# A second top-16 search over 128 sums of a head instead of 256, and one bf16 lookup for both of its sides

## The chip, the cores and the metric

The kernel runs on one core of one Trainium2 chip. The metric is device time in microseconds (us) of one launch, input to output. Its median of three runs is 3105.2 us (3104.71 to 3106.36).

## The reference

Four layers work on 2048 rows of 128 numbers, each adding to its input: a graph attention over a 2048 x 2048 adjacency, a feed-forward layer with product keys, a second graph layer and a router with 32 experts. The change lies in the product keys:

```python
sim = jnp.einsum('pbnhd,pkhd->pbnhk', q, pk_keys)       # two sides, 8 heads, 128 keys
scores, idx = jax.lax.top_k(sim, PK_TOPK)               # the 16 best keys of each side
idx0 = idx[0]
idx1 = idx[1] * NUM_KEYS
index = (idx0[..., :, None] + idx1[..., None, :])       # 16 x 16 pairs of a head
score = (scores[0][..., :, None] + scores[1][..., None, :])
final_scores, pk_idx = jax.lax.top_k(score, FINAL_TOPK) # the 16 best pairs
final_indices = jnp.take_along_axis(index, pk_idx, axis=-1)
final_scores = jax.nn.softmax(final_scores, axis=-1)
k = jnp.einsum('bnhk,bnhkd->bnhd', kv_scores, keys_table[ind])
v = jnp.einsum('bnhk,bnhkd->bnhd', kv_scores, values_table[ind])
```

For each row and head 16 pairs are picked. They name 16 rows of a table of 131072 rows, and these are summed with softmax weights to a key and a value for an attention.

## The kernel before

The 2048 rows are 16 tiles of 128. A written plan (`plan_steps`) lists the items that every engine goes through in the same order: `graph` (graph attention of a tile), `step`, `own` (a tile's attention to itself) and `end`. A tile has four steps. A step does two heads of each of several things at once: the pick for a later tile, a graph head for another, and the attention of two heads of the present tile over all earlier tiles, which grows from tile to tile. Engines meet only at semaphores, and each works through its own instructions in order.

GpSimd issues the gathers (L753): 128 for each tile, each 128 table rows of 256 numbers, into a ring of four slots with four gathers each. A gather into a slot waits until TensorE has used that slot's former rows (semaphore `rows_used`), and a tile's first gather waits for its indices (`idx_ready`). TensorE sums the rows with their weights (`sum_pair`, L804), at places that the plan sets between its attention matmuls; the plan calls each such place a fetch.

A pick is VectorE's. In `pick_keys` (L1410 to L1428) it takes the 16 best of 128 keys for two heads and two sides: MAX8 finds eight, MATCH_REPLACE8 strikes them out, FIND_INDEX8 finds their places, and MAX8 and FIND_INDEX8 take the next eight. Then it forms the 256 sums of a head (L1423, into `cand`, which lies over `sims`). In `pick_pairs` (L1433 to L1446) the same search runs over these sums; its last operation gives the score differences `top_d`. ScalarE takes their exponential (L1193) and, behind that in its order, copies row sums and transposed probabilities (L1065) for TensorE's values (L832). In `pick_rows` (L1452 to L1469) the place of a sum is split into two ranks, and each is looked up among 16: compare with 0 to 15 (L1457), multiply by the key numbers (L1462), add up (L1467). `pick_weights` makes the softmax. In between VectorE takes the maxima of the attention scores (`row_max`, L1399), the first head's ahead of `pick_keys` and the second's after `pick_pairs`. After four steps the codes of a tile are complete (L1653); TensorE turns them, ScalarE writes them as indices (L1217), and the gathers of that tile can begin.

The first four picks come before any gather. From then on the gathers of a tile run beside the picks of the next one. The last tile's gathers run beside no pick. Sixty of the 64 picks thus lie beside gathers.

Of the kernel before, what the change touches and what calls it, by code (L numbers as in the profile page):

```python
# [7 lines left out]
BF16 = mybir.dt.bfloat16  # L8
# [3 lines left out]
AX = mybir.AxisListType.X  # L12
P = 128
# [74 lines left out]
def build_network(nc, x, adj, W, WT, a, gamma, beta, WqpkT, pkT, Wq, kv_table, Wo, Hv,  # L88
# [4 lines left out]
    H, K = 8, 16  # L93
# [49 lines left out]
    with ExitStack() as ctx:  # L143
        def sb(name, shape, dt=F32):
            return ctx.enter_context(nc.sbuf_tensor(name, shape, dt))
# [31 lines left out]
        sims = sb("sims", [P, 4, P])  # L177
        scratch = sb("scratch", [P, 512])
        cand = sims[:, :, :].rearrange("p (e a) n -> p e (a n)", e=2)
# [15 lines left out]
        code_tile = sb("code_tile", [P, P])  # L195
        head_base = sb("head_base", [P, P])
        best = sb("best", [P, 2, 2, K])
        place = sb("place", [P, 2, 2, K], U32)
        placef = sb("placef", [P, 2, 2, K])
# [4 lines left out]
        key0 = sb("key0", [P, 2, K])  # L204
        key1 = sb("key1", [P, 2, K])
# [3 lines left out]
        iota16 = sb("iota16", [P, K])  # L209
# [75 lines left out]
        rposf = placef[:, :, :, :].rearrange("p a b k -> p (a b k)")[:, 0:32].rearrange("p (j k) -> p j k", j=4)  # L285
# [425 lines left out]
        def _(pool):  # L711
# [30 lines left out]
            pool.tensor_copy(iota16[:, :], iota_i[:, 0:K])  # L742
# [499 lines left out]
        def _(dve):  # L1242
# [162 lines left out]
            def pick_keys(p):  # L1405
# [16 lines left out]
                for e in range(2):  # L1422
                    dve.tensor_tensor(  # L1423
                        cand[:, e, :].rearrange("p (i j) -> p i j", j=K),
                        best[:, e, 0, :].rearrange("p (i o) -> p i o", o=1).to_broadcast([P, K, K]),
                        best[:, e, 1, :].rearrange("p (o j) -> p o j", o=1).to_broadcast([P, K, K]), ALU.add)
                dve.drain()
                dve.tensor_copy(placef[:, :, :, :], place[:, :, :, :])  # L1428

            def pick_pairs(p):  # L1430
                rest = lambda e: scratch[:, e * K * K:(e + 1) * K * K]
# [18 lines left out]
            def pick_rows(p):  # L1450
                s = p % STEPS
                dve.tensor_scalar(pos_hi[:, :, :], pos[:, :, :], 4, None, ALU.logical_shift_right)  # L1452
                dve.tensor_scalar(pos_lo[:, :, :], pos[:, :, :], K - 1, None, ALU.bitwise_and)
                dve.drain()
                for side, (where, key) in enumerate(((pos_hi, key0), (pos_lo, key1))):
                    hit = scratch[:, :].rearrange("p (n j) -> p n j", j=K)
                    dve.tensor_tensor(  # L1457
                        hit, where[:, :, :].rearrange("p e (n o) -> p (e n) o", o=1).to_broadcast([P, 2 * K, K]),
                        iota16[:, :].rearrange("p (o j) -> p o j", o=1).to_broadcast([P, 2 * K, K]), ALU.is_equal)
                    dve.drain()  # L1460
                    hit4 = scratch[:, :].rearrange("p (e n j) -> p e n j", e=2, j=K)
                    dve.tensor_tensor(  # L1462
                        hit4, hit4,
                        placef[:, :, side, :].rearrange("p e (o j) -> p e o j", o=1).to_broadcast([P, 2, K, K]),
                        ALU.mult)
                    dve.drain()
                    dve.reduce_sum(key[:, :, :].rearrange("p e n -> p (e n)"), hit, AX)  # L1467
                    dve.drain()
                dve.scalar_tensor_tensor(code_tile[:, s * 2 * K:(s + 1) * 2 * K],  # L1469
                                         key1[:, :, :].rearrange("p e n -> p (e n)"), float(P),  # L1470
                                         key0[:, :, :].rearrange("p e n -> p (e n)"), ALU.mult, ALU.add)
# [242 lines left out]
```

## Time and profile before

| what | value |
|---|---|
| median of three runs | 3105.2 us |
| span of the profiled execution | 3106.0 us |
| TensorE matmul busy | 2111.2 us (68%) |
| VectorE busy | 1779.8 us (57%) |
| GpSimd busy | 2006.6 us (65%) |
| ScalarE busy | 1054.6 us (34%) |
| chain that ended last | GpSimd 36%, TensorE 24%, VectorE 15%, issue 14% |

The profile is of one execution, whose own time is the 3106.0 us of its span, 0.8 us above the median and within the three runs. Busy time is a sum over stages that are limited by different engines. "issue" is time in which an engine waited for nothing that the profile shows; between gathers it is the steady pause of GpSimd. In the chain of waits an engine that is named did the work, or was late, at that moment; the rest of its busy time lies beside it.

### The profile page before, as it was taken

How to read it: one execution, taken by the hardware profiler on the slowest of the kernel's cores; microseconds unless marked ns; L12 is line 12 of the kernel's file. 1: busy time of each engine (PE TensorE's matmuls, PEld its weight loads, DVE VectorE, ACT ScalarE, POOL GpSimd, SP SyncE). 2: the span in 40 equal slices, each digit the busy share in tenths (PEclk: the TensorE clock that was granted, in tenths of full speed). 3: DMA queues.
4: the chain of work that ended last, by engine and by line, in shares of the span. 5: the costliest groups of instructions: out<-in, count | busy, mean ns of one | idle time of the engine just before them, and what ended most of it. 6: DMA issues, size and time to landing. Idle time of an engine off the chain costs nothing.

```text
span 3106.0 us, 41551 instructions
## 1 busy us (share of the span) xinstructions
PE 2111.2 (68%) x13498; PEld 1404.6 (45%) x13498; DVE 1779.8 (57%) x6330; ACT 1054.6 (34%) x2091; POOL 2006.6 (65%) x2075
## 2 busy tenths in 40 slices
PE   6265565657565666668676868686877867585788
PEld 4144343435343434445454545454555545353443
DVE  3737564646565665747475657566565746345741
ACT  3133232323232333334242434343444423232642
POOL 0066777777777777777777777777777777775000
PEclk8678686767687888879797989898898989797899
DMA  2023434343434444443434343434334343453310
GB/s 60 16 83 114 134 112 138 111 137 114 137 114 121 126 124 126 123 127 111 141 110 140 112 138 107 141 104 134 106 103 124 101 123 103 125 166 99 132 38 7
DMA packets 172568, 348.17 MB, mean 112 GB/s; under 512 B 38816, under 2 KB 93760, under 8 KB 170176
## 3 DMA queue, kind: packets, MB, share of 16 engines
q0 software_dynamic: 98304, 268.57, 30.2%
q1 hardware_dynamic: 71408, 71.71, 7.4%
q10 hardware_dynamic: 2640, 5.24, 0.5%
q8 instruction: 108, 1.77, 0.2%
q14 instruction: 108, 0.88, 0.1%
HBM read 333.83 MB, written 11.53 MB: 111 GB/s over the span
## 4 chain that ended last, share of the span: by engine, by line
POOL 36%; PE 24%; DVE 15%; issue 14%; ACT 6%; DMA 2%; DVEq 2%; SPq 0%; ACTq 0%; POOLq 0%
POOL ring L753 36%; PE acc L832 7%; PE wide L958 3%; PE turn L823 3%; DMA ring<-in_kv_table,idxT 2%; DVE kv L1349 2%; PE acc L421 2%; PE rowsum L804 1%; ACT att_p L1120 1%; ACT att_p L1184 1%; ACT pt_sb L1065 1%; DVE pos L1444 1%; DVE scratch L1436 1%; PE wide L461 1%; PE wide L454 1%
## 5 line engine op out<-in xcount | busy, mean ns | idle before, releaser
L753 POOL DMA_INDIRECT ring<-in_kv_table,idxT x2048 | 1999.0, 976 | 836.4 <-issue 607.7
L832 PE MATMUL acc<-kv,pt_sb 128*128 128x128 f32 x3968 | 596.7, 304 | 111.9 <-ACT pt_sb L1065 111.8
L804 PE MATMUL rowsum<-ring,w_block 128*32 128x256 f32 x4096 | 352.5, 444 | 446.8 <-DMA ring<-in_kv_table,idxT 443.2
L832 PEld LDWEIGHTS acc<-kv,pt_sb 128*128 128x128 f32 x3968 | 539.7, 213 | 160.2 <-ACT pt_sb L1065 160.0
L1065 ACT ACTIVATE pt_sb<-turn 128x512 f32<-128x512 f32 (+3 forms) x544 | 291.3, 559 | 351.1 <-PE turn L823 349.3
L804 PEld LDWEIGHTS rowsum<-ring,w_block 128*32 128x32 f32 x4096 | 100.4, 117 | 662.2 <-DMA ring<-in_kv_table,idxT 497.3
L958 PE MATMUL wide<-kv,qT 128*128 128x512 f32 (+3 forms) x576 | 258.1, 582 | 102.0 <-DVE gs L1349 87.2
L1349 DVE CUSTOM_DVE_ANT_0 kv<-wide,att_p 128x2048 f32<-128x2048 f32 x56 | 128.3, 2292 | 206.1 <-ACT att_p L1120 200.3
L823 PE MATMUL turn<-ident,att_p 128*128 128x128 f32 x960 | 162.7, 305 | 85.4 <-ACT kv L1082 64.9
L958 PEld LDWEIGHTS wide<-kv,qT 128*128 128x128 f32 x576 | 108.4, 205 | 226.2 <-issue 225.3
L1072 ACT ACTIVATE sums_sb<-rowsum 128x256 f32<-128x256 f32 x128 | 48.9, 382 | 453.8 <-PE rowsum L804 453.7
L823 PE MATMUL turn<-ident,kv 128*128 128x128 f32 x1024 | 170.1, 307 | 26.4 <-ACT kv L1082 16.9
L823 PEld LDWEIGHTS turn<-ident,att_p 128*128 128x128 f32 x960 | 123.7, 156 | 117.5 <-ACT kv L1082 78.4
L1120 ACT ACTIVATE att_p<-wide,src 128x2048 f32<-128x2048 f32 x56 | 110.1, 1966 | 185.5 <-PE wide L896 185.5
L1399 DVE TENSOR_REDUCE own_r<-wide 128x1 f32<-128x1024 f32 x112 | 103.6, 955 | 111.8 <-PE wide L958 109.2
L1133 ACT ACTIVATE kv<-kv,gs 128x2048 f32<-128x2048 f32 x64 | 128.0, 2001 | 108.6 <-DVE gs L1352 108.6
L1193 ACT ACTIVATE top_e<-top_d 128x32 f32<-128x32 f32 x64 | 14.7, 229 | 435.2 <-DVE top_d L1446 435.2
L823 PEld LDWEIGHTS turn<-ident,kv 128*128 128x128 f32 x1024 | 135.4, 159 | 56.9 <-issue 37.5
L1184 ACT ACTIVATE att_p<-wide,att_nm 128x1024 f32<-128x1024 f32 (+7 forms) x176 | 147.2, 843 | 4.6 <-DVE att_nm L1403 4.1
L1332 DVE TENSOR_TENSOR w_block<-wT,row_head 128x128 f32<-128x128 f32 x128 | 37.1, 291 | 154.0 <-PE rowsum L804 148.6
L1374 DVE TENSOR_SCALAR g_out<-acc,gs 128x32 f32<-128x32 f32 x64 | 16.1, 251 | 161.5 <-PE acc L832 159.2
L895 PE MATMUL wide<-kv,identb 128*128 128x512 bf16 x224 | 94.5, 422 | 1.4 <-DVE kv L1657 1.4
(256 smaller groups left out, 3237.0 us busy)
## 6 DMA issues: line engine op xcount, KB each, us to landing
ring<-in_kv_table,idxT POOLq DMA_INDIRECT x2048
kv<-in_adj SPq DMA_DIRECT2D x27, 1024.0 KB, 5.3
wq_pair<-in_Wq SPq DMA_DIRECT2D x64, 128.0 KB
v_dram<-sums_sb SPq DMA_DIRECT2D x128, 64.0 KB
kv<-v_dram SPq DMA_DIRECT2D x16, 512.0 KB, 3.9
att_p<-in_Wo SPq DMA_DIRECT2D x16, 512.0 KB, 5.3
kv<-in_adj ACTq DMA_DIRECT2D x5, 1024.0 KB, 7.4
x_dram<-x SPq DMA_DIRECT2D x17, 64.0 KB
```

The lines of the kernel that those rows point to most:

```text
L753: pool.indirect_dma_start(ring[:, slot, i, :], None, kv_table, bass.IndirectOffsetOnAxis(idxT[:, r % 2, u:u + 1], 0))\
L804: mm = pe.matmul(rowsum[32 * k:32 * k + 32, 0:ROW], w_block[:, at:at + 32], ring[:, slot, k, :], start=(tk == 0), stop=(tk == 3))
L823: mm = pe.transpose(turn[q % 2][:, b * P:(b + 1) * P], probs[:, col:col + P], ident[:, :])
L832: mm = pe.matmul(dst, pt_sb[:, q % 2, b * P:(b + 1) * P], rhs(4 * q + b), start=(q + b == 0), stop=(q == len(widths) - 1 and b == widths[q ...
L895: pe.matmul(wide[:, cols], identb[:, :], edge_hide[:, cols], start=True, stop=False)
L958: mm = pe.matmul(wide[:, c * 512:c * 512 + w * P], qT[:, h, :], kv[:, 4 * c:4 * c + w, h * P:(h + 1) * P], start=True, stop=True)
L1065: act.activation(pt_sb[:, q % 2, 0:w * P], turn[q % 2][:, 0:w * P], ACT.Copy).then_inc(copied, 1)
L1120: act.activation(bent, wide[:, 0:N], ACT.Relu, bias=src4[:, m // STEPS, m % STEPS:m % STEPS + 1], scale=4.0).then_inc(gat_bent, 1)
L1133: act.activation(probs, probs, ACT.Exp, bias=gs[:, s, 1:2], scale=SLOPE, accum_out=gs[:, s, 2:3]).then_inc(gat_exp, 1)
L1184: act.activation(att_p[:, lo:hi], wide[:, lo:hi], ACT.Exp, bias=att_nm[:, h:h + 1], accum_out=att_part[:, i, h:h + 1]).then_inc(p_made, 1)
L1349: dve.tensor_tensor_reduce(probs, wide[:, 0:N], bent, 1.0, -3e38, ALU.add, ALU.max, gs[:, s, 0:1]).then_inc(dst_used, 1)
L1399: dve.reduce_max(own_r[:, i:i + 1], wide[:, lo:hi], AX)
```

## The change

The 16 best of 256 sums of two sorted lists can lie only where rank i of one side and rank j of the other are small together. The changed kernel forms 128 sums of a head: ranks 0 to 6 of the first side with all 16 of the second (112), rank 7 with ranks 0 to 7 (8), and ranks 8 to 15 with rank 0 (8). The search of the second stage runs over these 128. A place below 120 splits into the two ranks as before; from 120 on it stands for rank 8 to 15 of the first side and rank 0 of the second, which three small operations on `pos_far` correct. The key numbers are kept in bf16 (`placeb`; they are below 128), and the lookup of both sides is one compare, one multiplication and one sum over 4 x 16 x 16 = 1024 bf16 elements in the place of three operations for each side over 512 fp32 elements.

```diff
-        cand = sims[:, :, :].rearrange("p (e a) n -> p e (a n)", e=2)
+        ROWS = K // 2
+        cand = sims[:, :, :].rearrange("p (e a) n -> p e a n", e=2)[:, :, 0, :]
+        hits = scratch[:, :].bitcast(BF16)
...
-                for e in range(2):
-                    dve.tensor_tensor(
-                        cand[:, e, :].rearrange("p (i j) -> p i j", j=K),
-                        best[:, e, 0, :].rearrange("p (i o) -> p i o", o=1).to_broadcast([P, K, K]),
-                        best[:, e, 1, :].rearrange("p (o j) -> p o j", o=1).to_broadcast([P, K, K]), ALU.add)
-                dve.drain()
-                dve.tensor_copy(placef[:, :, :, :], place[:, :, :, :])
+                first = best[:, :, 0, :]
+                second = best[:, :, 1, :]
+                dve.tensor_tensor(
+                    cand[:, :, 0:(ROWS - 1) * K].rearrange("p e (i j) -> p e i j", j=K),
+                    first[:, :, 0:ROWS - 1].rearrange("p e (i o) -> p e i o", o=1).to_broadcast([P, 2, ROWS - 1, K]),
+                    second.rearrange("p e (o j) -> p e o j", o=1).to_broadcast([P, 2, ROWS - 1, K]), ALU.add)
+                dve.tensor_tensor(cand[:, :, (ROWS - 1) * K:(ROWS - 1) * K + ROWS],
+                                  first[:, :, ROWS - 1:ROWS].to_broadcast([P, 2, ROWS]), second[:, :, 0:ROWS], ALU.add)
+                dve.tensor_tensor(cand[:, :, ROWS * K - ROWS:ROWS * K], first[:, :, ROWS:K],
+                                  second[:, :, 0:1].to_broadcast([P, 2, ROWS]), ALU.add)
+                dve.drain()
+                dve.tensor_copy(placeb[:, :, :, :], place[:, :, :, :])
...
-                rest = lambda e: scratch[:, e * K * K:(e + 1) * K * K]
+                rest = lambda e: scratch[:, e * P:(e + 1) * P]
...
-                for side, (where, key) in enumerate(((pos_hi, key0), (pos_lo, key1))):
-                    hit = scratch[:, :].rearrange("p (n j) -> p n j", j=K)
-                    dve.tensor_tensor(
-                        hit, where[:, :, :].rearrange("p e (n o) -> p (e n) o", o=1).to_broadcast([P, 2 * K, K]),
-                        iota16[:, :].rearrange("p (o j) -> p o j", o=1).to_broadcast([P, 2 * K, K]), ALU.is_equal)
...
+                dve.scalar_tensor_tensor(pos_far, pos[:, :, :], float(ROWS * K - ROWS), pos_lo[:, :, :],
+                                         ALU.is_ge, ALU.mult)
+                dve.drain()
+                dve.tensor_tensor(ranks[:, :, 0, :], pos_hi[:, :, :], pos_far, ALU.max)
+                dve.tensor_tensor(ranks[:, :, 1, :], pos_lo[:, :, :], pos_far, ALU.subtract)
+                dve.drain()
+                hit = hits.rearrange("p (g n j) -> p g n j", g=4, j=K)
+                dve.tensor_tensor(
+                    hit.rearrange("p g n j -> p (g n) j"),
+                    ranks[:, :, :, :].rearrange("p e c (n o) -> p (e c n) o", o=1).to_broadcast([P, 4 * K, K]),
+                    iota16b[:, :].rearrange("p (o j) -> p o j", o=1).to_broadcast([P, 4 * K, K]), ALU.is_equal)
+                dve.drain()
+                dve.tensor_tensor(
+                    hit, hit,
+                    placeb[:, :, :, :].rearrange("p e c (o j) -> p (e c) o j", o=1).to_broadcast([P, 4, K, K]),
+                    ALU.mult)
+                dve.drain()
+                dve.reduce_sum(keys[:, :, :, :].rearrange("p e c n -> p (e c n)"),
+                               hit.rearrange("p g n j -> p (g n) j"), AX)
+                dve.drain()
+                dve.scalar_tensor_tensor(code_tile[:, s * 2 * K:(s + 1) * 2 * K].rearrange("p (e n) -> p e n", e=2),
+                                         keys[:, :, 1, :], float(P), keys[:, :, 0, :], ALU.mult, ALU.add)
```

The lookup on VectorE in the first pick of the kernel before, from the split of the place to the codes:

```order
L1452 TENSOR_SCALAR pos_hi<-pos 128x32
L1453 TENSOR_SCALAR pos_lo<-pos 128x32
L1457 TENSOR_TENSOR scratch<-pos_hi,iota 128x512
L1462 TENSOR_TENSOR scratch<-scratch,placef 128x512
L1467 TENSOR_REDUCE key<-scratch 128x32
L1457 TENSOR_TENSOR scratch<-pos_lo,iota 128x512
L1462 TENSOR_TENSOR scratch<-scratch,placef 128x512
L1467 TENSOR_REDUCE key<-scratch 128x32
L1469 SCALAR_TENSOR_TENSOR code_tile<-key 128x32
```

The same place in the changed kernel, whose lines are its own (`keys` in the third row is the view `pos_far`):

```order
L1460 TENSOR_SCALAR pos_hi<-pos 128x32
L1461 TENSOR_SCALAR pos_lo<-pos 128x32
L1463 SCALAR_TENSOR_TENSOR keys<-pos,pos_lo 128x2x16
L1466 TENSOR_TENSOR ranks<-pos_hi,keys 128x2x16
L1467 TENSOR_TENSOR ranks<-pos_lo,keys 128x2x16
L1470 TENSOR_TENSOR scratch<-ranks,iota16b 128x1024
L1475 TENSOR_TENSOR scratch<-scratch,placeb 128x1024
L1480 TENSOR_REDUCE keys<-scratch 128x64
L1483 SCALAR_TENSOR_TENSOR code_tile<-keys 128x32
```

Two passes of three operations became one pass with twice the elements, behind three operations of 32 elements. The number of instructions from the split to the codes stays nine, and nothing around them changes its place on VectorE or on another engine.

## Rows read from the trace of the kernel before

**Rows 1.** Groups by line: busy us, mean ns, idle before, its releasers.
```profile
L753 POOL DMA_INDIRECT ring<-in_kv_table,idxT x2048 | 1999.0, 976 | 836.4 <-issue 607.7 <-ACT idxT L1217 165.4 <-PE rowsum L804 63.3
```

**Rows 2.** Line L753: min/median/max ns, first and last start; waits.
```profile
L753 POOL DMA_INDIRECT ring<-in_kv_table,idxT x2048: 940/946/2230, 171.7 to 2840.1; - x187
...
  PE rowsum L804: 63.3, 52
```

**Rows 3.** Stretches: length, busy PE, PEld, DVE, ACT, POOL, clock, DMA.
```profile
103.70:169.90 66.20, 6.22 (x6) 1.50 (x6) 60.01 (x257) 2.97 (x8) 0.00 (x0) 0.50 0.00 0
...
513.00:675.80 162.80, 101.00 (x643) 64.78 (x643) 93.90 (x358) 47.54 (x104) 123.78 (x128) 0.73 0.43 125
2155.80:2329.50 173.70, 136.41 (x915) 94.12 (x915) 106.95 (x375) 68.16 (x136) 124.52 (x129) 0.87 0.39 111
2841.70:3106.00 264.30, 206.97 (x729) 109.28 (x729) 120.87 (x300) 106.98 (x172) 2.28 (x4) 0.89 0.20 61
```

**Rows 4.** Chain that ended last, at the first gather: start us, us, what.
```profile
168.99 0.19 DVE code_tile L1469
...
171.73 1.12 POOL ring L753
```

**Rows 5.** GpSimd's waits (us, times, longest): 1820-2672, 1820-1987, 2503-2672 us.
```profile
POOL ring L753 <- PE rowsum L804: 39.5, 19, 5.3
POOL ring L753 <- PE rowsum L804: 3.4, 4, 1.9
POOL ring L753 <- PE rowsum L804: 7.8, 5, 5.3
```

**Rows 6.** Timeline, tile from 2156 us: start, us, instruction [idle before].
```profile
2207.28 0.23 ACT L1193 ACTIVATE top_e<-top_d 128x32 f32<-128x32 f32 x1 [6.80 <-DVE top_d L1446]
...
2208.32 1.16 PE L832 MATMUL acc<-kv,pt_sb 128*128 128x128 f32 x8 [2.00 <-ACT pt_sb L1065]
...
2209.88 0.69 DVE L1457 TENSOR_TENSOR scratch<-pos_hi,iota 128x512 f32<-128x512 uint32 x1
...
2209.99 1.39 POOL L753 DMA_INDIRECT ring<-in_kv_table,idxT  x1 [0.30 <-issue]
...
2211.69 0.95 POOL L753 DMA_INDIRECT ring<-in_kv_table,idxT  x1 [0.30 <-issue]
...
2212.17 0.69 DVE L1457 TENSOR_TENSOR scratch<-pos_lo,iota 128x512 f32<-128x512 uint32 x1
...
2221.07 0.94 POOL L753 DMA_INDIRECT ring<-in_kv_table,idxT  x1 [4.69 <-PE rowsum L804]
...
2255.39 0.94 POOL L753 DMA_INDIRECT ring<-in_kv_table,idxT  x1 [4.16 <-PE rowsum L804]
...
2288.09 0.94 POOL L753 DMA_INDIRECT ring<-in_kv_table,idxT  x1 [2.26 <-PE rowsum L804]
```

**Rows 7.** VectorE's groups by line, whole span, in the columns of rows 1.
```profile
L1462 DVE TENSOR_TENSOR scratch<-scratch,placef 128x512 f32<-128x512 f32 x128 | 89.5, 699 | 9.9 <-issue 0.4
...
L1467 DVE TENSOR_REDUCE key<-scratch 128x32 f32<-128x512 f32 x128 | 87.8, 686 | 9.7 <-issue 0.4
...
L1415 DVE FIND_INDEX8 place<-best,sims 128x8 uint32<-128x128 f32 x256 | 68.3, 285 | 0.0
...
L1410 DVE MAX8 best<-sims 128x8 f32<-128x128 f32 x256 | 55.2, 278 | 5.4 <-ACT sims L1170 5.4
...
L1438 DVE FIND_INDEX8 pos<-top,sims 128x8 uint32<-128x256 f32 x128 | 52.0, 419 | 0.0
...
L1433 DVE MAX8 top<-sims 128x8 f32<-128x256 f32 x128 | 47.6, 414 | 0.0
...
L1457 DVE TENSOR_TENSOR scratch<-pos_hi,iota 128x512 f32<-128x512 uint32 x64 | 44.3, 693 | 5.7 <-issue 1.2
...
L1657 DVE TENSOR_SCALAR kv<-kv 128x2048 bf16<-128x2048 f32 x15 | 18.5, 1236 | 0.1
...
L1521 DVE TENSOR_TENSOR o_sb<-o_sb,own_a 128x1024 f32<-128x1024 f32 x15 | 18.5, 1231 | 1.1
```

More of the change, by code:

```diff
@@ L198, in build_network @@
         place = sb("place", [P, 2, 2, K], U32)
-        placef = sb("placef", [P, 2, 2, K])
         top = sb("top", [P, 2, K])
@@ L203, in build_network @@
         pos_lo = sb("pos_lo", [P, 2, K], U32)
-        key0 = sb("key0", [P, 2, K])
-        key1 = sb("key1", [P, 2, K])
+        ranks = sb("ranks", [P, 2, 2, K], BF16)
+        placeb = sb("placeb", [P, 2, 2, K], BF16)
+        iota16b = sb("iota16b", [P, K], BF16)
+        keys = sb("keys", [P, 2, 2, K])
+        pos_far = keys[:, :, 0, :]
         top_d = sb("top_d", [P, 2, K])
@@ L208, in build_network @@
         top_s = sb("top_s", [P, 2, 2])
-        iota16 = sb("iota16", [P, K])
         iota32 = sb("iota32", [P, E])
@@ L284, in build_network @@
         rpos = place[:, :, :, :].rearrange("p a b k -> p (a b k)")[:, 0:32].rearrange("p (j k) -> p j k", j=4)
-        rposf = placef[:, :, :, :].rearrange("p a b k -> p (a b k)")[:, 0:32].rearrange("p (j k) -> p j k", j=4)
+        rposf = placeb[:, :, :, :].rearrange("p a b k -> p (a b k)")[:, 0:32].rearrange("p (j k) -> p j k", j=4)
         wide = ctx.enter_context(nc.psum_tensor("wide", [P, 2048], F32))
@@ L741, in _ @@
                                base=-64, pattern=[[-1, GH], [0, P]], channel_multiplier=1)
-            pool.tensor_copy(iota16[:, :], iota_i[:, 0:K])
+            pool.tensor_copy(iota16b[:, :], iota_i[:, 0:K])
             pool.tensor_copy(iota32[:, :], iota_i[:, 0:E]).then_inc(c_ident, 1)
@@ L1454, in pick_rows @@
                 dve.drain()
-                for side, (where, key) in enumerate(((pos_hi, key0), (pos_lo, key1))):
-                    hit = scratch[:, :].rearrange("p (n j) -> p n j", j=K)
-                    dve.tensor_tensor(
-                        hit, where[:, :, :].rearrange("p e (n o) -> p (e n) o", o=1).to_broadcast([P, 2 * K, K]),
-                        iota16[:, :].rearrange("p (o j) -> p o j", o=1).to_broadcast([P, 2 * K, K]), ALU.is_equal)
-                    dve.drain()
[L1461 to L1468, printed above, removed]
@@ L1469, in pick_rows @@
-                dve.scalar_tensor_tensor(code_tile[:, s * 2 * K:(s + 1) * 2 * K],
-                                         key1[:, :, :].rearrange("p e n -> p (e n)"), float(P),
-                                         key0[:, :, :].rearrange("p e n -> p (e n)"), ALU.mult, ALU.add)
+                dve.scalar_tensor_tensor(pos_far, pos[:, :, :], float(ROWS * K - ROWS), pos_lo[:, :, :],
+                                         ALU.is_ge, ALU.mult)
+                dve.drain()
+                dve.tensor_tensor(ranks[:, :, 0, :], pos_hi[:, :, :], pos_far, ALU.max)
```

## The prediction

> **What bounds the kernel now.** I read the GpSimd queue first, because the page's chain of waits spends more on it than on any other engine. One line of it, the row gathers, holds 2048 instructions from 171.7 to 2840.1 us, most of them 946 ns long [rows 1, 2]. They follow each other with 0.30 us between [rows 6], so a gather costs 1.25 us and the 128 gathers of a tile 160 us. In the whole span GpSimd waited for TensorE 63.3 us in 52 waits, of which the usual 0.30 us each (15.6) is no loss: 47.7 us are. It waited for ScalarE's indices 165.4 us, all of it ahead of the first tile [rows 1]. So the span is three pieces: 171.7 us until the first gather, some 2670 us of gathers, 264 us of tail without one [rows 3]. VectorE's picking counts only where it moves one of these.
>
> Second, the stretches. The 66.2 us ahead of the first gather are VectorE's alone: 60.0 us busy, TensorE 6.2 [rows 3]. The chain of waits runs through the four picks there without a break; the last codes are written at 169.0 and the first gather starts at 171.73 [rows 4]. In a middle tile (162.8 us) VectorE is busy 93.9 us and GpSimd goes at its own pace; a faster pick buys nothing there. A late tile (173.7 us) is longer because GpSimd is held by TensorE.
>
> Third, who holds TensorE there. From 1820 to 2672 us GpSimd waited for the row sums 39.5 us in 19 waits [rows 5], so 33.8 us above the usual gap. In the tile from 2156 us these are three waits, of 4.69, 4.16 and 2.26 us, one behind each step of picking. In the first of these steps ScalarE stood 6.80 us for VectorE's score differences, the last thing that the second pick stage makes, and the matmul behind its copy started 2.00 us late [rows 6]. So there the second pick stage is in the path, while the lookups after it are not: VectorE does them while TensorE multiplies.
>
> **The second stage.** MAX8 goes from 414 to 278 ns and FIND_INDEX8 from 419 to 285, as the same instructions over 256 sums and over 128 keys show [rows 7]. For each of its two heads a pick holds two of both, and one MATCH_REPLACE8, which streams the same elements and is taken at 134 as well: 2 x (2 x 136 + 3 x 134) = 1.35 us. The sums themselves: two additions of 256 become one of 224 and two of 16, half the elements and one instruction more. The slope is 1.06 ns an element (136 ns for 128 in MAX8), so 256 fewer give 0.27; the third instruction takes back some 0.10. That leaves 0.17 us.
>
> **The lookups.** Operations of 693, 699 and 686 ns, each twice, make 4.16 us; with six pauses of 0.076 (9.7 us over 128) 4.61 us. In their place stand three over 1024 bf16 elements, and three small ones that correct the rank. No row has two bf16 operands. The upper bound is the 1231 ns of a multiplication of 1024 fp32 pairs; the lower is 0.69, a factor of two that the trace shows only where one fp32 operand is read and bf16 written (2048 elements in 1236 ns) [rows 7]. For the compare and the sum I take 1.23: they are nearest to the fp32 rows, since the compare repeats one rank sixteen times and the sum is a reduction. For the multiplication I take the middle, 0.96. So 3.42 and three pauses of 0.08 make 3.66. The small ones cost 0.19 each by the row of a 32-element operation [rows 4], the last two overlapping, with their pauses 0.62. Sum 4.28, saving 0.33; with 1.23 thrice it is 0.06, with 0.69 thrice 1.68.
>
> The Trainium skill, "Vector Engine (DVE) Microarchitecture Reference", section 5.1, says that a two-source op on 16-bit operands runs two elements a cycle, but at one a cycle where one element is read 16 times over, as in the compare, and it lists no faster mode for a reduction. By it the three would take an estimated 1.23, 0.69 and 1.23, and the end would lie 1 us lower; no row of this trace shows it.
>
> **What reaches the end.** Ahead of the first gather all of it counts: 4 x (1.35 + 0.17 + 0.33) = 7.4 us. Behind it, only the late waits. A wait after the n-th step of a tile has n picks ahead of it since GpSimd was last ahead, so it may lose n times the part in the path: 1.35, and 0.17 more where the sums were in it; I take 1.4. In the tile shown, the lag adds up as 4.69, 8.85 and 11.11, less 0.30 a wait 4.4, 8.2 and 10.2; less 1.4, 2.8 and 4.2 it becomes at most 6.0. So this tile gets 4.2 back. The five late tiles lost 2.2, 6.1, 10.2, 9.0 and 6.3, the first and the last of them by 3.4 us in 4 waits and 7.8 in 5 [rows 5]; by the same reckoning they get back about 2.2, 4.2, 4.2, 5.1 and 2.8, which is 18.5. The 13.9 us that are left of the 47.7 lie ahead of these tiles, nearly all in the first one, beside graph work without a pick; they stay. With 0.7 for 1.4 (TensorE bound by something else after half the gain) it is 10; with 2.0, the whole gap of [rows 6], 24.
>
> **What the gathers pay.** The mean gather is 976 ns, the median 946 [rows 1, 2]: 2048 x 30 ns = 61 us of stretching. The cause stands in [rows 6]: the compare ran from 2209.88 to 2210.57, the gather that started inside it, at 2209.99, took 1.39 us and ended 0.81 behind the compare. The compare at 2212.17 began 0.48 inside a gather and cost it nothing. So an operation with two SBUF operands that already runs when a gather starts holds it until its end, less the 0.14 that the gather does without. At random phase an operation of length L costs (L - 0.14)^2 / (2 x 1.25): 0.122 us for 0.69, so 0.49 for the four of a pick, and 0.475 for one of 1.23. The multiplication behind it is then over (0.08 + 0.96 = 1.04) before the next gather starts (0.81 + 0.30 = 1.11). So 0.49 becomes 0.50 over the 60 picks beside gathers: +1 us, and the shorter additions give about 1 back. Zero, but this term is the one that can turn.
>
> The Trainium skill, "SBUF — State Buffer", section "Who interferes with whom", says that a two-input VectorE op contends with GpSimd only where GpSimd reads, and infers that descriptor generation is not stalled by it. The gather of 1.39 us disagrees and decides; by the page this term would be zero in every case, and the two rivals below that rest on it would fall to 15 us less gain and to no loss.
>
> **Sum.** 7.4 + 18.5 + 0 = 25.9, from 3106.0 of the profiled execution: 3080.1. That execution lies 0.8 above the median of the runs, 3105.2, so 3079.
>
> **Rivals.** (a) All three lookup operations run at two elements a cycle. For it: 16-bit operands throughout. Against it: the repeated rank, and a reduction that shows 686 ns for 512. Then a pick saves 1.35 + 0.17 + 1.68 = 3.2, four save 12.8; two short operations hold gathers 0.24 a pick, 15 us less; with 18.5 and 1 for the additions that is 47: 3058. Chance 0.12.
>
> (b) The late waits stay, because TensorE is late for another reason as soon as the pick is shorter (its rate in attention, or ScalarE's copies, which also stand in the late steps). For it: TensorE is busy 136 of 173.7 us there [rows 3]. Against it: the 2.00 us that it stands at just this place. What is left is the 7.4: 3098. Chance 0.12.
>
> (c) Slower: the compare, nearly as long as a gather's 1.25 us, is met by a gather in every pick, since the step is itself started by gathers and may come at a fixed phase. The hold is then up to 1.09 against 0.49. In the some 40 picks where GpSimd never waits that adds 24 us; in the 20 late ones 12 more, out of the 18.5. 24 - 7.4 - 6.5 = +10: 3115. It decides from a mean hold of about 0.9 a pick on. For it: one compare ran already as the gather started; against it: two compares of one pick stand at different phases, -0.11 and +0.48. Chance 0.04.
>
> (d) The forecast, with the lookups anywhere between 0.06 and 0.6 saved and the waits between 10 and 24 us: 3070 to 3090. Chance 0.72.
>
> **Numbers.** About 0.2%, 6 us, is what a measurement of this kernel can tell from no change. (d) and (a) are faster, (b) is split evenly between faster and the same, (c) is slower: 0.90, 0.06, 0.04. The range takes in (d) with most of (a) and leaves out the worse half of (b) and (c): 3060 to 3092.
>
> **What would show it.** The first gather starts at 164 us instead of 171.7. The five late tiles' waits for the row sums sum to 15 instead of 34 us, and middle tiles still take 162 to 165. The mean gather stays within 970 to 980 ns. Instructions of the second stage read 278 to 285 ns. ScalarE's wait of 6.80 is some 1.4 shorter, and the 2.00 of TensorE likewise. The forecast is wrong if gathers stretch to a mean above 985, if late tiles keep their 170 us and more, or if the compare takes more than 1.3 us.

## The result and the profile after

The changed kernel takes 3068.7 us (median of four runs, 3066.7 to 3070.5) against 3105.8 of the kernel before (3104.7 to 3107.9) on the same chip. The ratio is 0.9876, with an interval of 0.9864 to 0.9888, so some 37 us or 1.2% are gained. The forecast was 3079 with a range of 3060 to 3092.

The two profiled executions have spans of 3106.0 and 3067.1 us, a difference of 38.9. A span is some 1.8 us shorter than the time of its run (3067.1 of 3068.9), so the execution profiled before took about 3107.8 us and lay 2.6 above the median that the prediction started from, not 0.8. The forecast's 25.9 us of gain are not touched by that. Of the profiled executions below, those with picks 1 to 4 and 5 to 8 changed lie 11.8 and 8.9 us above their medians, the others within 3 us. The page of the changed kernel has these lines on busy time and on the chain of waits:

```profile
PE 2092.3 (68%) x13498; PEld 1378.0 (45%) x13498; DVE 1648.2 (54%) x6394; ACT 1054.8 (34%) x2091; POOL 2005.9 (65%) x2075
...
POOL 49%; PE 18%; issue 17%; DVE 9%; ACT 4%; DMA 2%; DVEq 1%; SPq 0%; ACTq 0%; POOLq 0%
```

VectorE is busy 132 us less, 1648 instead of 1780, and less than a third of it reached the end. The chain now lies on GpSimd for 49% of the span, where it was 36%, and on VectorE for 9% instead of 15%. What GpSimd itself says of the gathers answers [rows 1, 2]: busy us, mean ns, idle time before them by releaser, then the least, median and longest duration with the first and last start.

```profile
L756 POOL DMA_INDIRECT ring<-in_kv_table,idxT x2048 | 1998.4, 976 | 798.2 <-issue 614.7 <-ACT idxT L1220 155.5 <-PE rowsum L807 28.0
...
L756 POOL DMA_INDIRECT ring<-in_kv_table,idxT x2048: 940/946/2230, 161.8 to 2800.7; - x187
...
  PE rowsum L807: 28.0, 29
```

The gathers cost what they cost, 976 ns in the mean and 946 in the median. They start at 161.8 instead of 171.7 us, and GpSimd waits 28.0 us in 29 waits for TensorE instead of 63.3 in 52. These two differences, the waits net of the 0.30 us that each would have lasted anyway, are 9.9 and 28.4, together 38.3 of the 38.9. The stretches behind it, in the columns of [rows 3] (the four picks, a middle tile, the tail), and the waits of the five late tiles and of the first tile. Rows 3 begins the four picks 0.7 us ahead of the first MAX8; the line here and the table below begin with it.

```profile
103.06:159.96 56.90, 6.23 (x6) 1.50 (x6) 51.76 (x260) 2.37 (x7) 0.00 (x0) 0.50 0.00 0
497.90:661.10 163.20, 100.22 (x643) 63.10 (x643) 85.43 (x362) 47.65 (x104) 124.18 (x129) 0.73 0.43 125
2802.90:3067.10 264.20, 207.07 (x729) 109.44 (x729) 121.93 (x302) 106.92 (x172) 2.30 (x4) 0.89 0.19 61
```

```profile
POOL ring L756 <- PE rowsum L807: 12.2, 12, 2.9
...
POOL ring L756 <- PE rowsum L807: 10.5, 7, 3.0
```

The tail did not move (264.2 against 264.3), nor did a middle tile beyond a microsecond (163.2 against 162.8). Against [rows 5], the late tiles' 39.5 us in 19 waits became 12.2 in 12. The first tile, whose waits rows 5 does not hold, had 15.5 us in 7 before and has 10.5 in 7 now:

```profile
POOL ring L753 <- PE rowsum L804: 15.5, 7, 4.1
```

Account by pieces, worked out from the starts and ends of all gathers (waits net of the usual gap; "holds" is what the gathers took above 946 ns):

| piece | before | after | difference | predicted |
|---|---|---|---|---|
| four picks ahead of the first gather | 65.5 | 56.9 | -8.6 | -7.4 |
| start of the first pick | 104.4 | 103.1 | -1.3 | 0 |
| waits in the first tile | 13.4 | 8.3 | -5.1 | 0 |
| waits in the five late tiles, and in the last | 33.7 | 8.5 + 2.3 | -22.9 | -18.5 |
| holds of gathers | 61.6 | 61.0 | -0.6 | 0 |

The rest is 0.4 us in small pieces.

### The profile page after: what moved, and what is told of

It reads as the page before. It is cut to its first block, busy times and chain, and to the rows that moved or that the text cites. A ratio compares the mean times of both kernels' runs of the same rounds, so it can differ in the third digit from the quotient of the medians.

```text
span 3067.1 us, 41551 instructions
## 1 busy us (share of the span) xinstructions
PE 2092.3 (68%) x13498; PEld 1378.0 (45%) x13498; DVE 1648.2 (54%) x6394; ACT 1054.8 (34%) x2091; POOL 2005.9 (65%) x2075
## 4 chain that ended last, share of the span: by engine, by line
POOL 49%; PE 18%; issue 17%; DVE 9%; ACT 4%; DMA 2%; DVEq 1%; SPq 0%; ACTq 0%; POOLq 0%
POOL ring L756 49%; PE acc L835 4%; PE wide L961 2%; PE turn L826 2%; PE acc L424 2%; DMA ring<-in_kv_table,idxT 2%; DVE kv L1352 1%; PE rowsum L807 1%; PE wide L457 1%; PE wide L464 1%; ACT att_p L1123 1%; ACT pt_sb L1068 1%; ACT att_p L1187 1%; PE acc L876 1%; PE turn L418 0%
## 5 line engine op out<-in xcount | busy, mean ns | idle before, releaser
L756 POOL DMA_INDIRECT ring<-in_kv_table,idxT x2048 | 1998.4, 976 | 798.2 <-issue 614.7
L807 PE MATMUL rowsum<-ring,w_block 128*32 128x256 f32 x4096 | 366.1, 456 | 514.0 <-DMA ring<-in_kv_table,idxT 510.2
L835 PE MATMUL acc<-kv,pt_sb 128*128 128x128 f32 x3968 | 572.2, 296 | 77.6 <-ACT pt_sb L1068 77.5
L835 PEld LDWEIGHTS acc<-kv,pt_sb 128*128 128x128 f32 x3968 | 518.0, 205 | 122.2 <-ACT pt_sb L1068 122.0
L826 PE MATMUL turn<-ident,kv 128*128 128x128 f32 x1024 | 185.1, 326 | 24.2 <-ACT kv L1085 15.2
L826 PE MATMUL turn<-ident,att_p 128*128 128x128 f32 x960 | 148.1, 286 | 53.4 <-ACT kv L1085 29.9
L826 PEld LDWEIGHTS turn<-ident,kv 128*128 128x128 f32 x1024 | 148.4, 171 | 59.1 <-issue 40.8
L826 PEld LDWEIGHTS turn<-ident,att_p 128*128 128x128 f32 x960 | 111.7, 145 | 86.0 <-ACT kv L1085 43.8
```

What stands on the lines that cost most here:

```text
L756: pool.indirect_dma_start(ring[:, slot, i, :], None, kv_table, bass.IndirectOffsetOnAxis(idxT[:, r % 2, u:u + 1], 0))\
L807: mm = pe.matmul(rowsum[32 * k:32 * k + 32, 0:ROW], w_block[:, at:at + 32], ring[:, slot, k, :], start=(tk == 0), stop=(tk == 3))
L826: mm = pe.transpose(turn[q % 2][:, b * P:(b + 1) * P], probs[:, col:col + P], ident[:, :])
L835: mm = pe.matmul(dst, pt_sb[:, q % 2, b * P:(b + 1) * P], rhs(4 * q + b), start=(q + b == 0), stop=(q == len(widths) - 1 and b == widths[q ...
```

## The experiments

The theory that went in: the gain is made of three places (start, first tile, late tiles), the picks 9 to 44 count for nothing, and in the late tiles only the search is in the path. The rival was that VectorE's time counts wherever there are picks. The first four runs use both versions of the pick and differ only in which picks are the changed ones.

### The change in one place at a time

```diff
+            def is_new(p):
+                return p < STEPS
...
-                    pick_keys(p)
+                    (pick_keys if is_new(p) else pick_keys_old)(p)
...
-                    pick_pairs(p)
+                    (pick_pairs if is_new(p) else pick_pairs_old)(p)
...
-                    pick_rows(p)
+                    (pick_rows if is_new(p) else pick_rows_old)(p)
```

The condition is `p < STEPS` in the first run, `STEPS <= p < 2 * STEPS` in the second, `2 * STEPS <= p < 44` in the third and `p >= 44` in the fourth.

The first four picks:

> Only the four picks ahead of the first gather are the changed ones; the other 60 are those of the kernel before. Theory (three separate places: the start, the waits of GpSimd beside steps with a pick, nothing in the middle): the start alone gives 4 x 2.15 = 8.6 us, so -9 us within 3, first gather at 162 to 164 us. Rival (a shorter start is taken back, because the first tile's gathers then wait for graph work): 0 to -3 us.

Picks 5 to 8:

> Only the four picks beside the first tile's gathers (the 5th to 8th) are the changed ones. Theory from the trace of the changed kernel: three of the first tile's waits stand 24 us apart, one to a step with a pick, and lose 1.35 to 2.4 us each: -5 us within 3. By the prediction on record these waits stay: 0 us.

Picks 9 to 44:

> Only the 9th to 44th pick are the changed ones: those beside tiles in which GpSimd never waits. Theory: 0 us within 4 (only the phase of the gathers' holds can move it). Rival (VectorE's saving counts in every tile, about 37/64 us for a pick): -21 us.

The last twenty picks:

> Only the last 20 picks, beside the five late tiles, are the changed ones. Theory: the late waits fall from 34 us to 9 to 15, so -19 to -25 us. By the arithmetic on record -18.5. If the faster late tiles of the changed kernel came from a TensorE clock that merely happened to be higher, the gain is under 15 us.

| changed picks | median us | ratio to before | interval | against 3104.1 |
|---|---|---|---|---|
| 1 to 4 | 3096.2 | 0.997 | 0.996 to 0.9981 | -8 |
| 5 to 8 | 3098.7 | 0.9978 | 0.9968 to 0.9989 | -5 |
| 9 to 44 | 3104.7 | 1.0 | 0.9988 to 1.0012 | +1 |
| 45 to 64 | 3081.9 | 0.9925 | 0.9909 to 0.9941 | -22 |

The four sum to -35, against -37 of the whole. The rival fell: thirty-six shorter picks in the middle are worth nothing. The prediction's record left out the second line: it gave the first tile's waits no part in the gain. Had the late tiles been shorter only because TensorE's clock happened to be higher, the fourth run was expected to gain under 15 us; it gained 22. In its profile the late tiles' waits are 17.5 us in 14, near the changed kernel's 12.2 in 12, while the third run keeps 36.5 in 18:

```profile
POOL ring L763 <- PE rowsum L814: 17.5, 14, 3.3
...
POOL ring L763 <- PE rowsum L814: 36.5, 18, 4.7
```

The profiled executions of the first four also settle the 1.3 us of an earlier start. VectorE's first pick began at 104.2, 104.2, 104.1 and 101.1 us in them, and no pick stands ahead of it. So it is scatter of the execution, not gain.

### Search and lookup apart

The search alone keeps the 128 sums and the three small operations on `pos_far`, and takes back the six fp32 operations:

```diff
-                hit = hits.rearrange("p (g n j) -> p g n j", g=4, j=K)
...
+                for side, (where, key) in enumerate(((pos_hi, key0), (pos_lo, key1))):
+                    hit = scratch[:, :].rearrange("p (n j) -> p n j", j=K)
+                    dve.tensor_tensor(
+                        hit, where[:, :, :].rearrange("p e (n o) -> p (e n) o", o=1).to_broadcast([P, 2 * K, K]),
+                        iota16[:, :].rearrange("p (o j) -> p o j", o=1).to_broadcast([P, 2 * K, K]), ALU.is_equal)
...
```

> The search over 128 sums with the lookup of the kernel before (six fp32 operations), behind the three small corrections of the ranks. Theory: the start gives 4 x (1.52 - 0.6) = 3.7 us, the waits of first and late tiles go as in the changed kernel (28 us), the holds of gathers stay those of before: -28 to -35 us. Rival (half of the gain is the lookup's): about -18 us.

The lookup alone searches 256 sums and then uses the merged bf16 lookup, with two copies of the ranks to bf16 in the place of the three corrections:

```diff
-                dve.scalar_tensor_tensor(pos_far, pos[:, :, :], float(ROWS * K - ROWS), pos_lo[:, :, :],
-                                         ALU.is_ge, ALU.mult)
...
+                dve.tensor_copy(ranks[:, :, 0, :], pos_hi[:, :, :])
+                dve.tensor_copy(ranks[:, :, 1, :], pos_lo[:, :, :])
```

> The search over 256 sums as before, with the merged bf16 lookup of both sides. Theory: the lookup is in the path only at the start, 4 x 0.9 = 3.6 us; holds as before within 4: 0 to -7 us. Rival: about -18 us.

The search alone took 3068.8 us, ratio 0.9876 (0.9856 to 0.9896): as much as the whole change, and more than either theory gave it. The lookup alone took 3099.5, ratio 0.9982 (0.9969 to 0.9995), a gain of 7. The late tiles' waits tell why the search is the larger part; first the search alone, then the lookup alone:

```profile
POOL ring L759 <- PE rowsum L810: 14.9, 15, 3.0
...
POOL ring L757 <- PE rowsum L808: 41.3, 20, 6.0
```

With 128 sums the waits fall to 14.9 us, with 256 they stay at 41.3, whatever the lookup. So in the late tiles the search is in the path and the lookup is not, as predicted. Ahead of the first gather both count: VectorE's four picks take 65.8 us before, 61.9 with the search alone, 61.9 with the lookup alone and 57.2 with both (from the first MAX8 to the end of the codes). In the first tile the net waits, in the same order, are 13.4, 13.9, 8.6 and 8.3: there they fell with the lookup only. So the run with the search alone is worse than the whole by 4.6 us at the start and 5.6 in the first tile, and yet has the same time, because its gathers paid less:

```profile
L759 POOL DMA_INDIRECT ring<-in_kv_table,idxT x2048 | 1986.5, 970 | 810.1 <-issue 612.1 <-ACT idxT L1223 160.1 <-PE rowsum L810 38.0
```

1986.5 us in the place of 1998.4 are 12 less. Sorted by the operation that was running as a held gather started, the changed kernel's compares hold gathers for 34.2 us in all. The old compares and multiplications do so for 22.0 us here, but for 27.5 in the kernel before, where they are the same operations. By these profiles about half of the 12 goes with the shorter operations, and the other half with the phase at which they meet gathers; no run sets the phase by itself.

### What a long operation costs the gathers

The hold that the prediction priced at nothing on balance can be taken away or doubled. First, from the fifth pick on, the compare and the multiplication are each written in four operations over a quarter of the elements, with nothing else changed:

```diff
-                dve.tensor_tensor(
-                    hit.rearrange("p g n j -> p (g n) j"),
-                    ranks[:, :, :, :].rearrange("p e c (n o) -> p (e c n) o", o=1).to_broadcast([P, 4 * K, K]),
-                    iota16b[:, :].rearrange("p (o j) -> p o j", o=1).to_broadcast([P, 4 * K, K]), ALU.is_equal)
...
+                    for q in range(4):
+                        dve.tensor_tensor(
+                            hit[:, q, :, :], flat[:, q, :].rearrange("p (n o) -> p n o", o=1).to_broadcast([P, K, K]),
+                            iota16b[:, :].rearrange("p (o j) -> p o j", o=1).to_broadcast([P, K, K]), ALU.is_equal)
...
```

> The changed kernel with the compare and the multiplication of the lookup cut into four operations of 256 elements each, from the 5th pick on. VectorE does 0.4 to 0.5 us more for a pick. Theory (an operation with two SBUF operands holds a gather that starts inside it until its own end, and the gather gets in between two of them): holds fall from 34 us to 8, so 20 to 26 us less than the changed kernel, near 3045 us, and the mean gather falls from 976 to 965 ns or less. Rival (the hold lasts until VectorE's queue of such operations is empty): no gain, 0 to +5 us.

Second, in picks 9 to 44 the compare is run once more behind the codes; its result is not used:

```diff
+                if 2 * STEPS <= p < 44:
+                    dve.tensor_tensor(
+                        hit.rearrange("p g n j -> p (g n) j"),
...
```

> The changed kernel, in the 9th to 44th pick with the compare repeated behind the codes (its result is not used). VectorE has room there: busy some 82 of 163 us a tile. Theory of the holds: a gather held by the first compare lets the second next one start 2.4 us after that compare's end, which lies inside the repeated compare: up to 0.95 us a pick, +15 to +34 us over the changed kernel. Rival (gathers are stretched by something else that goes with the pick): 0 to +3 us.

The split kernel took 3044.4 us, ratio 0.9798 (0.9777 to 0.9818): 24 less than the changed kernel, though VectorE has six instructions more in a pick. The doubled one took 3099.2, ratio 0.9968 (0.9958 to 0.9978): 30.5 more than the changed kernel, for 36 operations of 1.22 us in picks of which the third run had shown that their length counts for nothing. The gathers' line of the split and of the doubled kernel:

```profile
L756 POOL DMA_INDIRECT ring<-in_kv_table,idxT x2048 | 1970.5, 962 | 801.2 <-issue 612.0 <-ACT idxT L1220 154.7 <-PE rowsum L807 34.4
...
L756 POOL DMA_INDIRECT ring<-in_kv_table,idxT x2048 | 2028.5, 990 | 798.6 <-issue 613.4 <-ACT idxT L1220 155.2 <-PE rowsum L807 30.0
```

Against the 1998.4 of the changed kernel that is 28 less and 30 more. How one hold looks, in the timeline of the changed, the doubled and the split kernel in turn (start, us, instruction):

```profile
2183.44 1.23 DVE L1470 TENSOR_TENSOR scratch<-ranks,iota16b 128x1024 bf16<-128x1024 bf16 x1
2183.77 1.72 POOL L756 DMA_INDIRECT ring<-in_kv_table,idxT  x1 [0.30 <-issue]
```

```profile
811.37 1.22 DVE L1486 TENSOR_TENSOR scratch<-ranks,iota16b 128x1024 bf16<-128x1024 bf16 x1
811.51 1.90 POOL L756 DMA_INDIRECT ring<-in_kv_table,idxT  x1 [0.31 <-issue]
```

```profile
1217.27 1.43 DVE L1484 TENSOR_TENSOR scratch<-ranks,iota16b 128x256 bf16<-128x256 bf16 x4
1217.69 1.16 POOL L756 DMA_INDIRECT ring<-in_kv_table,idxT  x1 [0.30 <-issue]
```

Each of these gathers ends 0.82 us behind the end of the operation that ran as it started: 2183.44 + 1.23 + 0.82 = 2185.49, which is 2183.77 + 1.72, and 811.37 + 1.22 + 0.82 = 813.41. In the split kernel the four pieces run for 1.43 us, longer than the one compare, yet the gather took only 1.16: it ended at 1218.85, which is 0.82 behind 1218.03, where the second piece was over (pieces of 0.42 that start 0.34 apart, worked out from the 1.43 of four); the third and the fourth did not hold it. So the gather is let through between two compares that follow each other closely.

Behind this reading stands a page of the Trainium skill: "SBUF — State Buffer", section "Who interferes with whom", has a two-input VectorE operation contend with GpSimd where GpSimd reads, and infers that descriptor generation is free of it. The first half fits these runs, and by it the prediction's term for the holds was not nothing, as it was read there: a gather reads its row numbers (`idxT`) from SBUF, and 52 gathers that started while a compare of the changed kernel ran were held. The inference does not carry over to such a gather as a whole, since the compare run twice cost 30 us. It fits only a compare that begins later: 41 of them began inside a gather, and each of these gathers took 0.94 to 0.96 us. That it is the reading of the row numbers which waits is argued from this, not shown. Of the split kernel's 24 us the compare is the cause and not the multiplication, which was cut too but held no gather in the changed kernel.

### A version that beats both

The same cut is made in other long VectorE operations beside gathers: the mask of a tile (one operand in fp32, bf16 written, 2048 elements in 1.22 us) and, for the first rows of the last layer, the same kind of mask (its lines are left out below) and a multiplication of 1536 elements.

```diff
-                    dve.tensor_scalar(edge_hide, adj_next, 0.0, HIDE, ALU.is_le, ALU.mult).then_inc(hide_ready, 1)
+                    for c in range(CH):
+                        cols = slice(c * 512, (c + 1) * 512)
+                        last = dve.tensor_scalar(edge_hide[:, cols], adj_next[:, cols], 0.0, HIDE, ALU.is_le, ALU.mult)
+                    last.then_inc(hide_ready, 1)
...
-                    dve.tensor_tensor(adj_row[i][:, 0:3, :], adj_row[i][:, 0:3, :],
-                                      score_b[:, 0:1536].rearrange("p (c n) -> p c n", c=3), ALU.mult)
+                    for c in range(3):
+                        dve.tensor_tensor(adj_row[i][:, c, :], adj_row[i][:, c, :], score_b[:, c * 512:(c + 1) * 512], ALU.mult)
```

> The kernel with the lookup cut into pieces, and besides: the edge mask of the next tile (one fp32 operand read, bf16 written, 2048 elements, 1.24 us) cut into four, and of the last layer's first rows the same mask into four and the multiplication of 1536 into three. Theory: a one-operand operation at two elements a cycle holds gathers in the same way, so the 9.6 us of holds beside the edge masks fall to 1 or 2, and the last tile's 9.1 to 5 or 6: 8 to 12 us less than with the lookup in pieces, near 3034 us. Rival (only operations with two SBUF operands hold gathers): 0 to -4 us, near 3042.

It took 3034.5 us, ratio 0.9773 (0.9753 to 0.9793), 10 us less than the split kernel and 34 less than the changed one. Its gathers take 955 ns in the mean:

```profile
L756 POOL DMA_INDIRECT ring<-in_kv_table,idxT x2048 | 1956.3, 955 | 803.5 <-issue 610.5 <-ACT idxT L1220 154.8 <-PE rowsum L807 38.3
```

Of the 61.0 us of holds 18.9 are left. The mask itself was a hold in both kernels, though it reads one operand only; in the changed one:

```profile
966.88 1.22 DVE L1670 TENSOR_SCALAR kv<-kv 128x2048 bf16<-128x2048 f32 x1
967.13 1.79 POOL L756 DMA_INDIRECT ring<-in_kv_table,idxT  x1 [0.31 <-issue]
```

A mask also holds a gather that started ahead of it, which no compare did. In the kernel before:

```profile
336.97 1.85 POOL L753 DMA_INDIRECT ring<-in_kv_table,idxT  x1 [0.30 <-issue]
...
337.48 1.22 DVE L1657 TENSOR_SCALAR kv<-kv 128x2048 bf16<-128x2048 f32 x1
```

The mask began 0.51 us into the gather, and the gather ended 0.12 behind the mask (338.82 and 338.70). Eight of the eleven masks of this line that began inside a gather did the same, at 0.34 to 0.51 us into it; the three that began at 0.54 us or later held nothing. With the masks of the last layer's first rows, masks account for 15.1 of the 61.6 us of holds before and for 15.3 of the 61.0 after.

## Why the prediction came out as it did

**The terms of a pick.** VectorE's groups of the changed kernel answer [rows 7]:

```profile
L1470 DVE TENSOR_TENSOR scratch<-ranks,iota16b 128x1024 bf16<-128x1024 bf16 x64 | 78.5, 1227 | 4.8
L1480 DVE TENSOR_REDUCE keys<-scratch 128x64 f32<-128x1024 bf16 x64 | 78.1, 1220 | 4.7
...
L1475 DVE TENSOR_TENSOR scratch<-scratch,placeb 128x1024 bf16<-128x1024 bf16 x64 | 44.3, 692 | 4.8
...
L1446 DVE FIND_INDEX8 pos<-top,sims 128x8 uint32<-128x128 f32 x128 | 34.9, 285 | 0.0
...
L1441 DVE MAX8 top<-sims 128x8 f32<-128x128 f32 x128 | 30.6, 281 | 0.0
```

The search came as read from the rows: 281 and 285 ns. The compare and the sum took 1227 and 1220 ns, where 1.23 was taken. The multiplication was mis-sized: the middle of its bounds, 0.96, was taken, and it took 692 ns, little more than half the compare's time for as many elements. That is 0.27 us more for each pick, or 1.1 of the 1.2 us by which the four picks gained more (8.6 for 7.4). Rival (a), all three at 0.69, fell with the compare. By "Vector Engine (DVE) Microarchitecture Reference" of the Trainium skill, section 5.1, the estimate was 1.23, 0.69 and 1.23 for the three; the rows agree with all of it. Where bounds lie a factor of two apart and a rule says which end each operation takes, the middle is the one value that it will not be.

**The first tile, the step that failed.** The prediction left 13.9 us of waits as they were, "nearly all in the first one, beside graph work without a pick; they stay". They do stand beside a pick. Picks 5 to 8 are made there, and the chain of waits of the kernel before runs through one from end to end:

```profile
302.98 0.25 DVE g_out L1374
...
307.62 0.18 DVE pos_hi L1452
...
312.54 0.06 DVE code_tile L1469
...
313.49 2.29 DVE kv L1349
...
326.64 0.25 DVE g_out L1374
```

From `g_out` VectorE searches, looks up, writes the codes, and only then makes the graph head's `kv` that ScalarE and TensorE wait for, until the next `g_out` 23.66 us later. The search and the lookup are both in the path here, since this stage has no attention on TensorE to hide the lookup. In the changed kernel the same way reads:

```profile
290.66 0.25 DVE g_out L1377
...
293.96 0.25 DVE pos_hi L1460
...
298.37 0.06 DVE code_tile L1483
...
312.11 0.25 DVE g_out L1377
```

Up to the codes it takes 7.71 us instead of 9.56: the search from `g_out` to `pos_hi` 3.30 for 4.64, the lookup from there to the codes 4.41 for 4.92. A step takes 21.45 instead of 23.66. The waits fell by 5.1 us, and the run with only these picks changed is 5 faster. The two halves do not add up here: with the lookup alone the waits are 8.6 us, with the search alone 13.9. Up to the codes the lookup alone takes 8.68 us in each step. The search alone takes 8.97, since its three small operations take back about half of its gain, and 9.28 in the same step as above. That step did not become shorter (23.87 us): one group of eight matmuls behind the codes took 1.58 us in the place of 1.09, at a granted clock of 0.71 over the step where it was 0.78. So TensorE's clock may move these waits too, and how much of the 13.9 is its doing stays open. The rows that show the picks in the path of the first tile were in the trace of before. The reading went by a middle step's picture of the late tiles and did not open the chain between 240 and 340 us.

**The late tiles: the mechanism held, the size was low.** The price was 1.4 us for each pick; the rows say the same of the part in the path. In the changed kernel's tile from 2133 us ScalarE stood 5.32 us for `top_d`, where [rows 6] have 6.80, and the matmul behind it started 0.53 late instead of 2.00:

```profile
2180.17 0.23 ACT L1196 ACTIVATE top_e<-top_d 128x32 f32<-128x32 f32 x1 [5.32 <-DVE top_d L1454]
...
2181.22 1.16 PE L835 MATMUL acc<-kv,pt_sb 128*128 128x128 f32 x8 [0.53 <-ACT pt_sb L1068]
```

But this tile got 8.9 us back where at most 4.2 was counted. By tiles the net waits were 2.2, 6.1, 10.2, 9.0 and 6.2 us and are 0, 0, 1.3, 4.5 and 2.6, with 2.3 new ones in the last tile. What the sum left out shows in TensorE's granted clock. The same stretch of work in the kernel before, three microseconds a row in the columns of [rows 3], first the place of the 2.00 us, then three later places:

```profile
2206.80:2209.80 3.00, 1.48 (x13) 1.48 (x14) 2.76 (x8) 1.48 (x4) 2.28 (x3) 1.00 0.47 141
2221.80:2224.80 3.00, 1.42 (x4) 0.73 (x5) 1.92 (x4) 1.28 (x1) 2.11 (x3) 0.99 0.32 90
2224.80:2227.80 3.00, 3.00 (x9) 1.00 (x11) 1.49 (x2) 0.86 (x3) 2.37 (x3) 0.50 0.36 97
2239.80:2242.80 3.00, 2.37 (x15) 2.13 (x16) 2.77 (x7) 1.42 (x4) 2.36 (x3) 0.83 0.32 93
2242.80:2245.80 3.00, 3.00 (x18) 3.00 (x18) 2.70 (x5) 1.54 (x3) 2.39 (x3) 0.60 0.31 94
2254.80:2257.80 3.00, 0.82 (x17) 0.28 (x9) 2.46 (x4) 1.45 (x4) 1.89 (x2) 1.00 0.33 87
2257.80:2260.80 3.00, 3.00 (x5) 1.21 (x6) 0.81 (x2) 2.09 (x2) 2.31 (x3) 0.68 0.39 109
```

TensorE stood for 1.52, 1.58, 0.63 and 2.18 of the 3 us in the first, second, fourth and sixth of these rows. Behind the last three of them the granted clock went from full speed (2.4 GHz) to half (1.2 GHz) for some microseconds: 0.50, 0.60 and 0.68 in the mean of 3 us. The three later places in the changed kernel:

```profile
2193.00:2196.00 3.00, 1.09 (x17) 0.42 (x16) 2.17 (x1) 1.55 (x3) 2.10 (x3) 1.00 0.45 134
2196.00:2199.00 3.00, 2.73 (x4) 1.21 (x5) 0.61 (x4) 2.10 (x2) 2.39 (x3) 0.53 0.42 113
...
2214.00:2217.00 3.00, 2.86 (x26) 2.67 (x24) 2.64 (x6) 1.95 (x4) 2.38 (x3) 1.00 0.34 104
2226.00:2229.00 3.00, 0.82 (x10) 0.31 (x3) 2.78 (x4) 1.42 (x4) 2.22 (x3) 1.00 0.33 87
2229.00:2232.00 3.00, 3.00 (x19) 1.30 (x21) 1.53 (x2) 2.10 (x3) 2.39 (x3) 1.00 0.42 119
```

The first fall is still there (0.53), the second and the third are not; at the third place TensorE stands as long as before, and the clock stays.

Over the tile the same 915 matmuls take 128.5 us at a mean clock of 0.91, for [rows 3]'s 136.4 at 0.87. The other runs go the same way: the search alone 128.48 at 0.91, the lookup alone 133.68 at 0.89.

```profile
2136.30:2301.20 164.90, 128.48 (x915) 88.44 (x915) 102.28 (x391) 68.06 (x136) 123.73 (x129) 0.91 0.41 117
...
2147.70:2318.90 171.20, 133.68 (x915) 92.60 (x915) 103.54 (x371) 68.17 (x136) 123.34 (x128) 0.89 0.39 113
```

So with the shorter waits this tile also had a higher clock. In the tiles on either side the matmuls took about as long as before (128.7 for 128.2, 133.3 for 134.7 us), so this goes with the tile of the largest gap and leaves open the 1.9 us more in the one ahead of it. No run changed the clock by itself; that it is cause and not company is argued from these rows, not shown. Nor need all of the 8.9 us be the change's. In the run with picks 1 to 4 changed, whose late picks are the old ones, the same tile had the higher clock as well:

```profile
2156.60:2325.60 169.00, 130.14 (x911) 89.24 (x915) 106.66 (x375) 67.98 (x136) 124.57 (x128) 0.90 0.39 114
```

Its net waits there were 5.4 us in the place of 10.2, while in the tile two places ahead they were 4.7 for 2.2, at a clock of 0.85 for 0.88. So a single tile's waits and clock move together by some microseconds where its picks stay as they were. Rival (b), that the late waits stay, fell: 22 us came from the late picks alone.

**The gathers.** The forecast of 970 to 980 ns for the mean was met at 976, in part by luck. The lookups' holds grew from 27.5 to 34.2 us, 0.57 a pick, where the prediction worked out 0.475 and then wrote 0.50; those of the additions and of the FIND_INDEX8 just ahead of them fell from 9.7 to 1.9, where about 1 was counted; so two misses of 6 to 7 us cancelled. And its rule, that an operation with two SBUF operands holds a gather if it already runs, leaves out the masks. Rival (c), the kernel slower because the compare is met in every pick, did not come about here. Its mechanism is real all the same. The doubled compare cost 0.85 us for each of its 36 (30.5 / 36), near the 0.9 from which the prediction let it decide, while the operations in their own places stayed near the 0.50 of random phase: cutting the compare and the multiplication gave back 28 us of holds over 60 picks, 0.47 each.

**The run with the search alone** missed its expectation on the good side, since neither theory had 12 us of holds in it. The forecast for the profiled execution was 3080.1, and 3067.1 was measured. Of the 13.0 between them 1.2 are the four picks, 5.1 the first tile, 4.4 the late tiles, 1.3 the start, and 1.0 the holds and small pieces.

## What to carry to other kernels

Open the chain of waits in every place where the bounding engine waits before writing that a wait "stays": the same routine was wholly in the path in one stage, half in it in another and out of it in a third. Where an engine issues a long row of indirect gathers, count VectorE's operations beside it by their longest single piece rather than by their sum, since the lookup in short pieces that together took longer was worth 24 us. A tile's waits on TensorE can move with its clock as well as with the change, so read the granted clock of the stretch beside the wait, in a run whose code there is the old one too.

## What was not expected of the hardware

- A compare holds a gather to its own end, not to the end of a row of compares. A gather of 946 ns took 1.72 and 1.90 us beside one compare of 1.23, and 1.16 beside four pieces that ran for 1.43 us together.
- An operation with one fp32 operand that writes bf16, 2048 elements in 1.22 us, holds a gather that starts during it (1.79 us) and also one that started up to 0.51 us ahead of it (1.85 us). A compare of the same length does only the first.
- In the profiles of the runs with picks 1 to 4 and 5 to 8 changed the gathers' time above 946 ns sums to 71.5 and 69.4 us. But the median gather is 949 ns there, 3 ns more for each of 2048; above their own median the holds are 65.4 and 63.3. A sum over the 946 ns of another profile would have called those 6 us holds.
